# Several stages of a six-block transformer kernel: selective scan and its product in halves, written-out expert loops, reordered first loads and statistics, and the feed-forward input norm on ScalarE

### What is the reference?

```python
x = x + xattn(ln(x), ctx, key_padding_mask)   # A: 16 heads, keys from a context of 128; ends in ln1, FFN(512, gelu), ln2
x = x + mamba(ln(x))                          # see below
x = x + experts(ln(x))                        # U: 8 experts, top 2, relu
x = x + xattn(ln(x), ctx, mask)               # B
x = x + attn(ln(x))                           # C: windowed self attention
x = x + experts(ln(x))                        # V: 8 experts, top 1, gelu

# inside A, behind the attention
x = layernorm(query + attn_out, ln1_g, ln1_b)
ffn = gelu(x @ W1 + b1) @ W2 + b2
return layernorm(x + ffn, ln2_g, ln2_b)

# inside mamba: 256 channels, 16 states, 64 time steps
dA = exp(delta[..., None] * A)
dBx = (delta * xc)[..., None] * Bm[:, :, None, :]
h = dA_t * h + dBx_t                          # for every time step
y = einsum('bdn,bn->bd', h, c_t)
```

### What was edited?

It has four parts. In mamba the product and the scan are each issued as two instructions of half the width, the drains between them are replaced by waits on semaphores, and some drains of the chunk's other work go away. `X` is loaded in four pieces, its statistics are written out and taken piece by piece, buffers are cleared and the first norm is finished ahead of the constants, and the first two context loads are issued ahead of the later weights. The loops of the expert stages over their tiles are written out. In the feed-forward ScalarE makes the normalised input, the moments of the first 28 tiles are made before the last tile of attention A is done, `moments` moves ahead of `close`, and the turned input has a PSUM bank of its own.

```diff
 # mamba, vector
-                        bx = PS[:, B_X:B_X + HALVES, :]
-                        nc.vector.tensor_tensor(bx, u[:, q, :, :], PS[:, B_B, :].unsqueeze(1).to_broadcast(
-                            [P, HALVES, CHUNK]), ALU.mult).then_inc(Z["bx_ready"], 1)
-                        dve.drain()
+                        for m in range(HALVES):
+                            if n >= 1 or not is_first(c):
+                                dve.wait_ge(Z["h_ready"], HALVES * DSTATE * c + HALVES * (n - 1) + m + 1)
+                            nc.vector.tensor_tensor(PS[:, B_X + m, :], u[:, q, m, :], PS[:, B_B, :], ALU.mult
+                                                    ).then_inc(Z["bx_ready"], 1)
                         dve.wait_ge(Z["dA_ready"], DSTATE * c + n + 1)
                         if n >= NH or not is_first(c):
                             dve.wait_ge(Z["hC_ready"], DSTATE * c + n - NH + 1)
-                        nc.vector.tensor_tensor_scan(hs[:, n % NH, :, :].rearrange("p m n -> p (m n)"),
-                                                     dA[:, n % NA, :, :, :].rearrange("p m b q -> p (m b q)"),
-                                                     bx.rearrange("p m n -> p (m n)"),
-                                                     0.0, ALU.mult, ALU.add).then_inc(Z["h_ready"], 1)
-                        dve.drain()
+                        for m in range(HALVES):
+                            dve.wait_ge(Z["bx_ready"], HALVES * DSTATE * c + HALVES * n + m + 1)
+                            nc.vector.tensor_tensor_scan(hs[:, n % NH, m, :],
+                                                         dA[:, n % NA, m, :, :].rearrange("p b q -> p (b q)"),
+                                                         PS[:, B_X + m, :], 0.0, ALU.mult, ALU.add
+                                                         ).then_inc(Z["h_ready"], 1)
 # start
 ...
-            dve.wait_ge(s("x_in"), 16)
-            with dve.Fori(0, TILES) as t:
-                take_stats(X, t)
-            dve.drain()
+            phases[0]["clear"](dve)
+            for i in range(XPIECES):
+                dve.wait_ge(s(f"x_in{i}"), 16)
+                for t in range(i * TILES // XPIECES, (i + 1) * TILES // XPIECES):
+                    take_stats(X, t)
+            moments_vector(dve, "A")
 ...
-            act.dma_start(X[:], src["x"].rearrange("(t p) d -> p t d", p=P)).then_inc(s("x_in"), 16)
+            for i in range(XPIECES):
+                ts = slice(i * TILES // XPIECES, (i + 1) * TILES // XPIECES)
+                act.dma_start(X[:, ts, :], src["x"].rearrange("(t p) d -> p t d", p=P)[:, ts, :]
+                              ).then_inc(s(f"x_in{i}"), 16)
+            moments_scalar(act, "A")
 ...
             ld(sel[:], src["sel"])
+            phases[0]["sync_first"](sp)
             for dst, ap in later():
 # experts (the loads on the sync engine likewise)
-                turns = (NT - 1 - NIN) // NIN
-                for j in range(NIN):
-                    step(j, j)
-                with eng.Fori(0, turns) as i:
-                    for q in range(NIN):
-                        step(NIN * i + NIN + q, q)
-                for j in range(NIN + NIN * turns, STEPS):
+                for j in range(STEPS):
                     step(j, j % NIN)
 # attention A, vector and scalar, in the last steps
+                    if a == "A" and isinstance(t, int) and t == LAST - 1:
+                        feed["most_variance"](dve)
+                    if a == "A" and isinstance(t, int) and t == LAST:
+                        feed["most_moments"](dve)
 ...
+                    if a == "A" and isinstance(t, int) and t == LAST:
+                        moments_scalar(act, "F0")
 # feed-forward, scalar
                     if not is_last(c):
                         evacuate(c + 1)
+                    if not isinstance(c, int) or c + 2 < CHUNKS:
+                        prepare(act, c + 2, q)
                     if not is_first(c):
                         root(act, c - 1)
 ...
+            def prepare(act, c, q):
 ...
+                for k in range(TPC):
+                    t = TPC * c + k
+                    last = nc.scalar.activation(x1s[:, q, k, :], tile_of(X1, t), ACT.Identity,
+                                                bias=shift1[:, bass.ds(t, 1)], scale=rstd[:, bass.ds(t, 1)])
+                last.then_inc(Z["n1_ready"], 1)
 # feed-forward, vector
                 def chunk(c, q):
-                    if not isinstance(c, int) or c + 2 < CHUNKS:
-                        prepare(c + 2, q)
                     if not is_first(c):
                         correct(c - 1)
                         second_norm(c - 1)
                     add_up(c, q)
+                    moments(c)
                     if not is_first(c):
                         close(c - 1)
-                    moments(c)
```

More of the change, by code:

```diff
@@ L15 @@
 BATCH, SEQ, D = 64, 64, 128
+XPIECES = 4
 CTX = 128
@@ L47 @@
 MASKED = -float(2 ** 100)
-NORMS = ("A", "F1", "U", "B", "C", "V")
+NORMS = ("A", "F0", "F1", "U", "B", "C", "V")
 TOP = 30.0
@@ L337, in attention, with load, sync_first @@
             QN = BPT * HG * SEQ
+            def load(sp, t, p=None):
+                p = parity(t, p)
+                ctx_t = src["ctx"].rearrange("(t b) k d -> t k b d", b=BPT)
+                sp.dma_start(ctxb[:, p, :, :],
+                             ctx_t[bass.ds(t, 1), :, :, :].rearrange("a k b d -> k (a b) d")
+                             ).then_inc(ctx_in[p], 16)
+            def sync_first(sp):
+                if a == "B":
+                    sp.wait_ge(Z["tr_done"], base["tr_done"])
+                load(sp, 0)
+                load(sp, 1)
             def sync(sp):
@@ L341, in sync @@
                     return
[L342 to L348, removed]
                 if a == "B":
-                    sp.wait_ge(Z["tr_done"], base["tr_done"])
-                load(0)
-                load(1)
+                    sync_first(sp)
                 with sp.Fori(0, (TILES - 2) // 2) as i:
@@ L356, in sync @@
                         sp.wait_ge(Z["tr_done"], base["tr_done"] + 2 * i + p + 1)
-                        load(2 * i + p + 2, p)
+                        load(sp, 2 * i + p + 2, p)
             def tensor(pe):
@@ L608, in vector @@
                 dve.drain()
+            def vector(dve):
+                if a != "A":
+                    clear(dve)
                 if a == "A":
@@ L731, in scalar @@
             def scalar(act):
-                moments_scalar(act, a)
+                if a != "A":
+                    moments_scalar(act, a)
                 act.wait_ge(Z["ones_ready"], base["ones_ready"] + 1)
@@ L890, in turn @@
                     for k in range(TPC):
-                        last = nc.tensor.transpose(PS[:, 0, k * P:(k + 1) * P], x1s[:, q, k, :], ident[:])
+                        last = nc.tensor.transpose(PS[:, TR, k * P:(k + 1) * P], x1s[:, q, k, :], ident[:])
                     last.then_inc(Z["tr_done"], 1)
@@ L914, in scalar @@
                 loaded_late(act)
-                moments_scalar(act, "F1")
                 def evacuate(c):
                     act.wait_ge(Z["tr_done"], c + 1)
-                    nc.scalar.activation(x1T[:], PS[:, 0, :], ACT.Copy).then_inc(Z["xT_ready"], 1)
+                    nc.scalar.activation(x1T[:], PS[:, TR, :], ACT.Copy).then_inc(Z["xT_ready"], 1)
                 def chunk(c, q):
@@ L927, in chunk @@
                         evacuate(c + 1)
+                    if not isinstance(c, int) or c + 2 < CHUNKS:
+                        prepare(act, c + 2, q)
                     if not is_first(c):
                         root(act, c - 1)
+                prepare(act, 0, 0)
+                prepare(act, 1, 1)
+                moments_scalar(act, "F1")
                 evacuate(0)
@@ L935, in rows @@
                 return rows_in[name][:].unsqueeze(1).to_broadcast([P, TPC, D])
+            def prepare(act, c, q):
+                if not (isinstance(c, int) and c < 2):
+                    act.wait_ge(Z["x1_ready"], c - 1)
+                    act.wait_ge(Z["tr_done"], c - 1)
+                if isinstance(c, int) and c == 0:
+                    act.wait_ge(Z["shift_ready"], 1)
+                if isinstance(c, int) and c == CHUNKS - 1:
+                    act.wait_ge(Z["shift_ready"], 2)
+                for k in range(TPC):
[3 more added lines that the diff above has]
+                last.then_inc(Z["n1_ready"], 1)
@@ new lines, in shift, with most_variance, most_moments @@
+            def shift(dve, ts):
+                nc.vector.scalar_tensor_tensor(shift1[:, ts], mean[:, ts], -1.0, rstd[:, ts], ALU.mult, ALU.mult
+                                               ).then_inc(Z["shift_ready"], 1)
+            def most_variance(dve):
+                variance(dve, lambda k: stats[:, MOST, k], lambda k: nt[:, k, MOST], mean[:, MOST], s("var_ready"))
+            def most_moments(dve):
```

(42 more changed lines are left out.)

44 lines of the change are left out of this document (24 added, 20 removed).

### Where does the old version spend its time?

The page is one execution under the profiler, slowest core; times in us unless marked ns, Lnnn a source line. Parts: engine busy times, 40 slices in busy tenths (PEclk is TensorE's granted clock), DMA queues, the critical chain, the costliest instruction groups (busy, mean ns, idle before and its releaser), DMA issues.

```text
span 2046.9 us, 56316 instructions
## 1 busy us (share of the span) xinstructions
PE 1659.5 (81%) x20475; PEld 1092.8 (53%) x20476; DVE 1329.1 (65%) x2564; ACT 957.1 (47%) x2220; POOL 792.1 (39%) x541
## 2 busy tenths in 40 slices
PE   1999997767788778877763889389999979998585
PEld 1777774433333323332253778366676646666575
DVE  3666665758999999899964434555555556667423
ACT  1555554446666666666422555233343323332343
POOL 0111113435666676676636744211111022222553
PEclk9999998988889888988966989789999979997788
DMA  4000030000000000000002321400000300000223
GB/s 129 18 15 15 15 103 1 0 1 0 1 0 1 0 0 0 0 0 0 0 15 70 77 55 56 109 17 16 13 15 13 99 3 0 0 0 10 71 60 112
DMA packets 88425, 56.81 MB, mean 28 GB/s; under 512 B 15832, under 2 KB 81235, under 8 KB 88336
## 3 DMA queue, kind: packets, MB, share of 16 engines
q1 hardware_dynamic: 80128, 40.87, 7.7%
q0 software_dynamic: 7168, 12.71, 1.9%
q10 hardware_dynamic: 1040, 2.10, 0.4%
HBM read 38.71 MB, written 19.01 MB: 28 GB/s over the span
## 4 chain that ended last, share of the span: by engine, by line
PE 55%; DVE 23%; issue 6%; DVEq 4%; POOL 3%; DMA 3%; ACT 2%; POOLq 2%; SPq 1%; ACTq 0%
DVE hs L1341 11%; PE PS L487 7%; DVE PS L1335 6%; PE PS L1586 5%; PE PS L1575 4%; PE PS L524 4%; PE PS L492 3%; PE PS L531 3%; PE PS L1151 3%; PE PS L514 2%; PE PS L445 2%; PE PS L541 2%; PE PS L388 2%; POOL rows_by_expert L1846 2%; PE PS L465 2%
## 5 line engine op out<-in xcount | busy, mean ns | idle before, releaser
L824 POOL TENSOR_TENSOR qexp<-qT,mask 128x512 f32<-128x512 f32 (+1 forms) x96 | 127.4, 1327 | 734.4 <-DVE qT L629 458.4
L1400 POOL TENSOR_TENSOR hC<-hs,Cb 128x1024 f32<-128x1024 f32 x128 | 313.6, 2450 | 183.5 <-DVE hs L1341 151.7
L1341 DVE TENSOR_TENSOR_SCAN hs<-dA,PS 128x1024 f32<-128x1024 f32 x128 | 292.7, 2287 | 20.4 <-issue 20.1
L1151 PE MATMUL PS<-hC,ident 128*128 128x512 f32 x512 | 276.3, 667 | 13.0 <-POOL hC L1400 9.7
L641 DVE TENSOR_REDUCE negm<-PS 128x8 bf16<-128x1024 f32 (+1 forms) x160 | 195.0, 1219 | 57.9 <-PE PS L445 53.2
L786 ACT ACTIVATE pT<-PS 128x512 f32<-128x512 f32 x192 | 107.4, 595 | 163.6 <-PE PS L492 102.6
L1246 ACT ACTIVATE dA<-delta,Aneg 128x504 f32<-128x504 f32 x256 | 167.9, 705 | 21.7 <-DVE delta L1301 21.3
L1335 DVE TENSOR_TENSOR PS<-u,PS 128x1024 f32<-128x1024 f32 x128 | 157.1, 1228 | 27.5 <-PE PS L1163 11.4
L1151 PEld LDWEIGHTS PS<-hC,ident 128*128 128x128 f32 x512 | 104.8, 211 | 129.3 <-issue 101.2
L1586 PE MATMUL PS<-E_W,hT 128*128 x1024 | 145.1, 286 | 14.0 <-issue 10.9
L487 PE MATMUL PS<-qexp,kT 32*128 32x256 f32 x1024 | 144.9, 400 | 3.9 <-ACT pT L783 1.8
(11 more groups left out here) (284 smaller groups left out, 3327.3 us busy)
## 6 DMA issues: line engine op xcount, KB each, us to landing
xin<-rows_by_expert SPq DMA_DIRECT2D x128, 65.0 KB, 1.8
ctxb<-in_ctx SPq DMA_DIRECT2D x64, 128.0 KB, 2.1
E_W<-in_ffn_W SPq DMA_DIRECT2D x32, 256.0 KB, 5.6
yb<-rows_by_token_U SPq DMA_DIRECT2D x16, 256.0 KB, 4.7
rows_by_expert<-zrows SPq DMA_DIRECT2D x32, 65.0 KB
yb<-rows_by_token_V SPq DMA_DIRECT2D x8, 256.0 KB, 4.0
out<-X SPq DMA_DIRECT2D x8, 256.0 KB, 3.8
rows_by_expert<-XN,idx_g POOLq DMA_INDIRECT x96, 2.4
```

Of the source, the lines that this page charges most:

```text
L824: nc.gpsimd.tensor_tensor(qexp[:, p, 0:QN].rearrange("p (b h q) -> p b h q", b=BPT, h=HG), qT[:, p, :].rearrange("p (b q) -> p b q", b=BPT ...
L1151: last = nc.tensor.matmul(PS[:, B_Y[m], :], ident[:], hC[:, n % NX, m, :], start=n == 0, stop=n == DSTATE - 1)
L1341: nc.vector.tensor_tensor_scan(hs[:, n % NH, :, :].rearrange("p m n -> p (m n)"), dA[:, n % NA, :, :, :].rearrange("p m b q -> p (m b q)") ...
L1400: nc.gpsimd.tensor_tensor(hC[:, n % NX, :, :], hs[:, n % NH, :, :], Cb[:, n % 2, :].unsqueeze(1).to_broadcast([P, HALVES, CHUNK]), ALU.mul ...
```

### What were the times without the change?

| what | value |
| --- | --- |
| median of 3 runs | 2049.23 us (2047.66 to 2054.95) |
| profiled execution: its time / its span | 2048.73 / 2046.9 us |
| mean granted TensorE clock | 0.906 of full speed |
| busy: TensorE | 1659.5 us (81%) |
| busy: VectorE | 1329.1 us (65%) |
| busy: ScalarE | 957.1 us (47%) |
| busy: GpSimd | 792.1 us (39%) |
| last tile of attention A: statistics begin | 328.38 us |
| first GpSimd work of the feed-forward begins | 334.37 us |
| first scan of mamba begins | 468.77 us |

### What did the forecast say?

The prediction added the parts by stage, with VectorE bounding mamba and ScalarE becoming the feed-forward's limit: 2049 - 14 - 4 + 3 - 9 - 8 = 2017 us, range 1997 to 2036 us.

### Faster or slower?

Change in run time: -2.5%.

The changed kernel takes 1998.38 us (median of 4 runs, 1995.5 to 2001.38) against 2049.05 us for the kernel before, measured beside it. The ratio is 0.9748, with a 95% interval from 0.972 to 0.9775: 50.7 us less. The profiled execution of the changed kernel has a span of 1993.4 us, 53.5 us less than that of before.

The account below looks back on a forecast made before the run.

Parts of the forecast that it names:

- Start: Kernel start: X in four pieces, written-out statistics and clearing during the wait put the first norm near 25 us; -14 us.
- Entry to the feed-forward: Attention to feed-forward: most moments are ready early, so GpSimd's first work begins some 4 us sooner; -4 us.
- Feed-forward: Feed-forward stage: four norm instructions and the table load stand before the root, ScalarE becomes the limit; +3 us.
- Mamba: Mamba stage, bounded by VectorE: halving and no drains give 0.07 us less for each of 128 states; about -9 us.
- Expert loops: Expert stages U and V: VectorE's 1.94 us wait for TensorE at the loop's end, 12 loop turns, part hidden; -8 us.
- The way to a slower time: Mamba halves cost +32 us, ScalarE adds 1.2 us per feed-forward chunk, only start's gain kept: near 2067 us; slower 0.03.

### Why was the prediction right in direction and too small in size?

The measured outcome, 50.7 us less (2049.05 to 1998.38 us) where 32 us less were forecast (2017 us), is a sum of four parts, and the largest is mamba. Put back exactly as it was, with everything else changed, it made the kernel take 2017.4 us instead of 1998.4: 19.0 us. The start is 16.0 us; entry to the feed-forward and the feed-forward itself are 5.3 and 8.8 us; the written-out loops are 4 to 7.5 us in expert stage U. Attention A ran 2.3 us longer, with a mean granted clock of 0.99 instead of 1.00; near its end there is a stretch in which 16 small matrix multiplications take 0.65 us instead of 0.43. Why the clock fell there was not examined; over the changed kernel and its seven variants this stage took 288.9 to 292.7 us.

That the time fell inside the forecast range is partly luck: it lies 1.4 us above the range's lower end of 1997 us. Four of the five terms were forecast too low, those of the feed-forward and of mamba by 10 us and more each, and only the 17 us that mamba gave back by a conflict the prediction did not have (below) kept the time in: with that conflict avoided the kernel took 1981.5 us.

**Start: right.** Forecast was a gain of 14 us because statistics overlap the load and leave their loop; it was 16.0 us. With start and expert loops put back together the first tile was turned at 40.2 us again instead of 24.1, and the kernel took 2021.4 us, 23.1 more: room for the whole 16 us and the loops.

**Entry to the feed-forward: right.** Forecast 4 us, measured 5.3 us.

**Feed-forward: wrong, the step that failed.** The prediction took a chunk for 8.1 us long and concluded that ScalarE, with norm and table load before its root, would become the limit: 3 us slower. It became 8.8 us faster. A length of 8.1 us is that of the chunks at the end of the stage, which no longer prepare another one. In the middle the roots are 12.6 us apart, and the same line that showed ScalarE waiting 4.17 us for VectorE (5.10 us a chunk earlier) said that it had room. The table load of 1.28 us was nothing new: before the change too it stood in front of the root, and the wait came behind it. Only the norm was new, 1.64 us where 1.2 were estimated, and it fits into that wait. After the change ScalarE still waits for VectorE before four of five roots, and the roots are 10.05 us apart. With the norm alone back on VectorE they were 11.9 us apart and the stage took 91.3 us instead of 87.5. VectorE's norm lay on the path there, and the prediction gave taking it away no gain. This is some 4 us of the 8.8; the source of the rest stays open.

**Mamba: right in mechanism, wrong in two sizes that partly cancel.** Forecast was 0.07 us per state, 9 us in all. A plain state fell from 3.84 to 3.42 us, six times that. The prediction took off the two gaps of 0.16 us behind the drains and put 0.25 us back for two more instructions. The gaps did go, but a half behind a half costs nothing here, since its start overlaps the other's end: the halves of a product took 683 ns each and only 1.18 us from the first product half to the first scan half. The whole state, 3.42 us, is even shorter than its two whole instructions alone were (2.29 + 1.23 us). With whole instructions and semaphores in place of the drains the period was 3.76 us. That kernel raised its semaphores by two, and of two kernels with drains that differ in this step alone the one with steps of one stood at 3.84 us and the other at 3.94. So the semaphores in place of the drains are 0.08 to 0.18 us of the 0.42, and the halves, which put another instruction between a result and its reader, are the other 0.24 to 0.34 us.

Then 0.42 us over 128 states would be 54 us, and the stage gave 16.7 us between its first and last scan. Where it went: not every state is a plain one. VectorE's idle time in the stage fell by 33.3 us (51.9 to 18.6), and the rest of its busy time by 8.8 us through the overlap of the halves: 42.1 us. Against that stand 25.4 us in two steps of each chunk, the excess and the subtraction, which grew from 19.4 to 44.8 us together. They have all their operands in SBUF, as GpSimd's multiplication has, and the one that starts second waits for the other: the later one took 3.41 us where it takes 1.23 us (VectorE) or 2.35 us (GpSimd) alone. Before the change VectorE started the excess first, by 0.03 or 0.04 us, in six of seven chunks. Now the excess waits up to half a microsecond for ScalarE's operand, and GpSimd is ahead of it by 0.39 to 0.49 us in all seven; and GpSimd slips in between the two halves of the subtraction. The prediction had no term for this. The Trainium skill has the rule, on the page "SBUF — State Buffer", section "SBUF: two separate sides": the port pair that the two engines share is an exclusive lock; of a VectorE instruction with two inputs in SBUF and a GpSimd instruction, whichever starts first holds it for its whole length, and the other is blocked. The trace agrees, nearly to the full wait: blocking to the end would make it 3.55 us (1.23 - 0.03 + 2.35), and it was 3.41. Making GpSimd wait until VectorE has done these two steps brought the kernel from 1998.4 to 1981.5 us and the scans from 540.3 to 521.9 us; making only the subtraction whole brought it to 1990.1 us. So some 17 us of what the halves earned were given back here; the time VectorE was rid of was 27.3 us, but its waits for TensorE grew from 13.7 to 19.3 us.

**Expert loops: near in sum, not in place.** Forecast 8 us over both stages; U's tiles fell from 188.6 to 181.2 us and took 188.7 us when the loops were rolled up again. Six other kernels with written-out loops lie between 181.8 and 184.3 us, so the gain is 4 to 7.5 us. V gave none that shows: 105.8 us before, 107.4 us after, 111.1 us with the loops rolled up again.

**The way to a slower time.** Its sum does not hold what it names. Mamba's +32 us with only the start's 14 us kept is 2067 us; the 1.2 us for every feed-forward chunk, some 10 us more, are left out. Neither came about.

### What carries over to other kernels?

Read the length of a repeated step from two equal events in the middle of the stage, not from the chain at its end, and ask of a wait whether it is room that moved work can fill. Where one engine's instructions depend on each other in pairs, cutting them into halves that interleave can hide the whole gap (3.84 to 3.42 us a state here); a drain replaced by a wait on the instruction just issued leaves most of it (3.76 us). And where VectorE works from SBUF alone beside GpSimd, decide the order with a semaphore: settling it was worth 17 us here. Left to chance it can hang on little: with mamba's instructions whole, the start was won or lost by 0.01 to 0.04 us, and losing it cost VectorE 24 us.

### What did the runs show of the hardware that was not expected?

- With product and scan whole and a drain behind each, raising their semaphores by two instead of one, with the waits scaled to match, lengthened the gaps around product and scan from 0.16 and 0.16 us to 0.23 and 0.19 us, and so a plain state from 3.84 to 3.94 us. The kernels differ by 34 us (2051.4 against 2017.4 us): 24 of them are the excess and the subtraction, as GpSimd then starts ahead of the excess in six of seven chunks instead of one. Why the step matters stays open.
- When VectorE and GpSimd both work from SBUF alone, the second does not slow down in proportion but waits: 3.41 us for a GpSimd multiplication that takes 2.35 us alone, with VectorE 0.03 us ahead, and 3.41 us for a VectorE step that takes 1.23 us alone, with GpSimd 0.02 us ahead; the first one keeps its own length (1.23 and 2.34 us).
- The products and scans, which read one operand from PSUM, kept their length beside GpSimd throughout (in the changed kernel 666 to 697 ns for a half product and 1185 to 1218 ns for a half scan).
